# Two-layer sequence kernel: the order of the steps in the loop body, made cyclic

### What does this kernel compute?

```python
x = _layernorm(x + _L0_attn_ref(x, ...))  # linear attention, 16 heads of 8: cumulative sum of k v^T
x = _layernorm(x + _L0_ffn_ref(x, ...))   # fp4 blocks of 16, quantised and back: x, weights, h
                                          # h = silu(gate(x)) * up(x), 352 wide; then down(h)
x = _layernorm(x + _L1_attn_ref(x, ...))  # rotary, causal window of 64, softmax, 16 heads
x = _layernorm(x + _L1_ffn_ref(x, ...))   # ternary weights: silu(w1 x) * (w2 x), 512 wide,
                                          # gelu(h1 .), gelu(h2 .), w3
```

### What does the change do?

The list becomes cyclic: each entry now carries its own shift of the batch, so the start of the list may hold the end of the a stream (shift 0 there, 1 elsewhere) and of the c stream (shift -1). The seam of the loop moves with it, from behind `a_normed2` to ahead of the second matmul layer's first group. The two parts of each half of the first feed-forward's quantiser (`a_quanth`) move from among the second's gate steps (`c_gate`) to among its first hidden steps, the last one over the seam. `b_turnqk` stands behind the first two `a_scores` and no longer ahead of them; `a_norm` stands ahead of `b_score` 0; `d_normed` stands behind `c_hidden` 1, 1; some `d_hidden`, `d_out`, `a_up`, `b_norm` and `c_turn` steps change places too. `body` skips the entries whose batch does not exist. No instruction is added to a batch or taken from it.

```diff
--- before.py
+++ after.py
@@ -287,18 +287,22 @@
 
 
         ORDER = [
-            ("a_turn",), ("a_proj", 0), ("d_hidden", 2, 2, 0), ("b_turn",), ("a_proj", 1), ("b_proj",), ("b_values",),
-            ("d_hidden", 2, 2, 1), ("b_turnqk",), ("a_scores", 0), ("a_scores", 1), ("b_max", 0), ("d_hidden", 2, 3, 0),
-            ("a_scores", 2), ("a_scores", 3), ("b_max", 1), ("d_hidden", 2, 3, 1), ("a_state", 0), ("b_max", 2), ("d_out", 0),
-            ("a_state", 1), ("b_max", 3), ("a_values",), ("d_out", 1), ("b_split",), ("d_norm",), ("a_y", 0), ("b_turnm",),
-            ("a_y", 1), ("b_score", 0), ("a_norm",), ("d_normed",), ("a_normed",), ("a_quant",), ("b_score", 1), ("b_weigh", 0),
-            ("b_score", 2), ("b_weigh", 1), ("b_out", 0), ("a_turnq",), ("b_norm", 0), ("b_weigh", 2), ("b_normed", 0), ("b_out", 1),
-            ("a_gate", 0), ("b_norm", 1), ("a_up", 0), ("a_gate", 1), ("a_up", 1), ("b_normed", 1), ("a_gate", 2), ("c_turn",),
-            ("a_up", 2), ("c_gate", 0), ("a_gate", 3), ("a_up", 3), ("c_gate", 1), ("a_quanth", 0, 0), ("c_gate", 2), ("c_gate", 3),
-            ("c_hidden", 1, 0, 0), ("c_hidden", 1, 0, 1), ("a_quanth", 0, 1), ("c_hidden", 1, 1, 0), ("c_hidden", 1, 1, 1),
-            ("c_hidden", 1, 2, 0), ("a_turnh", 0), ("a_quanth", 1, 0), ("c_hidden", 1, 2, 1), ("c_hidden", 1, 3, 0), ("c_hidden", 1, 3, 1),
-            ("a_quanth", 1, 1), ("c_hidden", 2, 0, 0), ("c_hidden", 2, 0, 1), ("a_turnh", 1), ("c_hidden", 2, 1, 0), ("a_down",),
-            ("c_hidden", 2, 1, 1), ("a_norm2",), ("a_normed2",),
+            (-1, "c_hidden", 2, 0, 0), (0, "a_quanth", 1, 1), (-1, "c_hidden", 2, 0, 1), (0, "a_turnh", 1), (0, "a_down"),
+            (1, "a_turn"), (-1, "c_hidden", 2, 1, 0), (1, "a_proj", 0), (-1, "c_hidden", 2, 1, 1),
+            (-1, "d_hidden", 2, 2, 0), (0, "b_turn"), (1, "a_proj", 1), (0, "a_norm2"), (0, "a_normed2"), (0, "b_proj"),
+            (-1, "d_hidden", 2, 2, 1), (0, "b_values"), (-1, "d_hidden", 2, 3, 0), (1, "a_scores", 0), (1, "a_scores", 1),
+            (0, "b_turnqk"), (1, "a_scores", 2), (1, "a_scores", 3), (0, "b_max", 0), (1, "a_state", 0),
+            (-1, "d_hidden", 2, 3, 1), (0, "b_max", 1), (1, "a_state", 1), (-1, "d_out", 0), (0, "b_max", 2),
+            (1, "a_values"), (-1, "d_out", 1), (0, "b_max", 3), (0, "b_split"), (-1, "d_norm"), (1, "a_y", 0),
+            (1, "a_y", 1), (0, "b_turnm"), (1, "a_norm"), (1, "a_normed"), (1, "a_quant"), (0, "b_score", 0),
+            (0, "b_score", 1), (0, "b_weigh", 0), (0, "b_score", 2), (0, "b_weigh", 1), (0, "b_out", 0), (1, "a_turnq"),
+            (0, "b_norm", 0), (0, "b_weigh", 2), (0, "b_normed", 0), (0, "b_out", 1), (1, "a_gate", 0), (1, "a_up", 0),
+            (0, "b_norm", 1), (1, "a_gate", 1), (0, "b_normed", 1), (1, "a_up", 1), (0, "c_turn"), (1, "a_gate", 2),
+            (1, "a_up", 2), (0, "c_gate", 0), (1, "a_gate", 3), (1, "a_up", 3), (0, "c_gate", 1), (0, "c_gate", 2),
+            (0, "c_gate", 3), (0, "c_hidden", 1, 0, 0), (0, "c_hidden", 1, 0, 1), (0, "c_hidden", 1, 1, 0),
+            (0, "c_hidden", 1, 1, 1), (-1, "d_normed"), (0, "c_hidden", 1, 2, 0), (1, "a_quanth", 0, 0),
+            (0, "c_hidden", 1, 2, 1), (1, "a_quanth", 0, 1), (0, "c_hidden", 1, 3, 0), (0, "c_hidden", 1, 3, 1),
+            (1, "a_turnh", 0), (1, "a_quanth", 1, 0),
         ]
 
         NORM_PARTS = (1, 1, 2, 1)
@@ -314,25 +318,26 @@
 
             return ps[:, :, 0:M * BLOCKS * C].rearrange("p r (m k n) -> p r m k n", m=M, k=BLOCKS)
 
-        BATCH = {"a": 1, "b": 0, "c": 0, "d": -1}
-
-        def body(steps, i, streams="abcd"):
-            for name, *which in ORDER:
-                if name in steps and name[0] in streams:
-                    steps[name](i + BATCH[name[0]], *which)
+        A_STEPS = [step[1:] for step in sorted(ORDER, key=lambda step: -step[0]) if step[1][0] == "a"]
+
+        def body(steps, i):
+            for shift, name, *which in ORDER:
+                idx = i + shift
+                if name in steps and not (isinstance(idx, int) and (idx >= B or idx < (name[0] == "a"))):
+                    steps[name](idx, *which)
 
         def all_bodies(eng, steps):
-            body(steps, 0, "abc")
+            body(steps, 0)
             with eng.Fori(1, B - 1) as i:
                 body(steps, i)
-            body(steps, B - 1, "bcd")
-            body(steps, B, "d")
+            body(steps, B - 1)
+            body(steps, B)
 
         def first_half(steps, j, late):
 
-            at = ORDER.index(("a_quant",)) + 1
-            for name, *which in ORDER[at:] if late else ORDER[:at]:
-                if name in steps and name[0] == "a":
+            at = A_STEPS.index(("a_quant",)) + 1
+            for name, *which in A_STEPS[at:] if late else A_STEPS[:at]:
+                if name in steps:
                     steps[name](j, *which)
 
         def since(eng, s, count):
```

### What did one profiled run look like?

How to read it: one execution, slowest core, us unless ns; L and a number is a source line. 1 busy time by engine, 2 the same in 40 slices (tenths; PEclk the granted TensorE clock), 3 DMA queues, 4 the chain that set the end, 5 groups by cost and what they waited for, 6 DMA issues and landing times.

```text
span 974.5 us, 28616 instructions
## 1 busy us (share of the span) xinstructions
PE 750.7 (77%) x12835; PEld 584.8 (60%) x12835; DVE 527.2 (54%) x1049; ACT 347.4 (36%) x561; POOL 108.5 (11%) x138
## 2 busy tenths in 40 slices
PE   2655577799868986698868987699868896697686
PEld 1542456487746776476746775477746676475565
DVE  4263574565467365565468365565558365565330
ACT  1311234245324433245324533245324533243241
POOL 1000000020111101020111101020101102020112
PEclk9765678889988999889978998999978998899888
DMA  6000000000000000000000000000000000000000
GB/s 197 2 12 1 1 3 14 1 1 2 4 24 0 4 3 25 1 1 3 4 24 0 3 3 25 1 1 3 5 23 0 3 3 14 0 1 2 13 0 11
DMA packets 13496, 10.64 MB, mean 11 GB/s; under 512 B 752, under 2 KB 12096, under 8 KB 13376
## 3 DMA queue, kind: packets, MB, share of 16 engines
q1 hardware_dynamic: 13376, 8.74, 3.0%
HBM read 6.64 MB, written 2.10 MB: 9 GB/s over the span
## 4 chain that ended last, share of the span: by engine, by line
PE 55%; DVE 24%; issue 11%; ACT 5%; POOL 4%; SPq 1%; DMA 0%; POOLq 0%; DVEq 0%; ACTq 0%
PE bank L1126 6%; PE bank L1122 6%; PE bank L1123 5%; PE bank L893 3%; PE bank L1134 3%; PE bank L933 3%; DVE rope_c L754 3%; PE quad L993 3%; PE bank L1073 3%; PE bank L952 2%; PE bank L934 2%; DVE x L656 2%; POOL ln_rs L398 2%; PE quad L834 2%; PE bank L1103 2%
## 5 line engine op out<-in xcount | busy, mean ns | idle before, releaser
L1122 PE MATMUL bank<-hid_f,hh_T 128*128 128x512 f32 x256 | 111.8, 437 | 0.0
L1126 PE MATMUL bank<-hid_f,hh_T 128*128 128x512 f32 x256 | 105.9, 414 | 3.0 <-POOL hid_f L403 3.0
L1123 PE MATMUL bank<-hid_f,hh_T 128*128 128x512 f32 x256 | 105.5, 412 | 0.0
L396 POOL TENSOR_TENSOR ln_ve<-ln_mv,eps 128x4 f32<-128x4 f32 (+1 forms) x40 | 8.0, 199 | 603.4 <-DVE ln_mv L647 603.4
L403 POOL TENSOR_TENSOR hid_f<-shared,hid_f 128x512 fp32r<-128x512 f32 x32 | 43.2, 1349 | 223.9 <-ACT hid_f L528 223.9
L741 DVE TENSOR_REDUCE max_w<-quad 128x16 f32<-128x1536 f32 x32 | 56.1, 1753 | 18.1 <-PE quad L1006 18.1
L1126 PEld LDWEIGHTS bank<-hid_f,hh_T 128*128 128x128 f32 x256 | 51.5, 201 | 18.3 <-POOL hid_f L403 6.4
L1122 PEld LDWEIGHTS bank<-hid_f,hh_T 128*128 128x128 f32 x256 | 52.1, 203 | 12.3 <-ACT shared L532 0.2
L483 ACT ACTIVATE shared_w<-bank 128x352 f32<-128x352 f32 x32 | 14.9, 464 | 122.7 <-PE bank L934 122.7
L1123 PEld LDWEIGHTS bank<-hid_f,hh_T 128*128 128x128 f32 x256 | 52.1, 204 | 10.2
L1103 PE MATMUL bank<-xT_f,w_T 128*128 128x512 f32 x64 | 34.2, 534 | 29.1 <-DVE shared L772 22.4
(11 more groups left out here) (202 smaller groups left out, 1780.1 us busy)
## 6 DMA issues: line engine op xcount, KB each, us to landing
x_in<-in_L_attn_X_dram SPq DMA_DIRECT2D x8, 256.0 KB, 3.0
hh_nat<-in_L_ffn_h_w_dram SPq DMA_DIRECT2D x2, 1024.0 KB
out_dram<-x_out SPq DMA_DIRECT2D x8, 256.0 KB, 2.4
shared_w<-in_L_ffn_w_w_dram SPq DMA_DIRECT2D x2, 256.0 KB
cst<-in_consts_dram SPq DMA_DIRECT2D x1, 436.0 KB, 3.4
x<-in_L_ffn_w_w_dram SPq DMA_DIRECT2D x1, 256.0 KB
yT_w<-in_L_attn_w_attn_dram SPq DMA_DIRECT2D x1, 192.0 KB, 2.9
shared_w<-in_L_ffn_w_down_dram SPq DMA_DIRECT2D x1, 176.0 KB, 3.0
```

Of the source, the lines that this page charges most:

```text
L1122: pe.matmul(ps, w[:, 0, k, :], x[:, 0, k, :], start=(k == 0), stop=False)
L1123: pe.matmul(ps, w[:, 1, k, :], x[:, 0, k, :], start=False, stop=False)
L1126: last = pe.matmul(ps, w[:, 0, k, :], x[:, 1, k, :], start=False, stop=(k == NK - 1))
```

### How long did it take before?

| what | value |
|---|---|
| median of 3 runs | 982.1 us (981.72 to 989.43) |
| the profiled execution | 976.31 us, span 974.5 us, granted TensorE clock 0.88 |
| TensorE (PE) busy | 750.7 us, 77% of the span |
| VectorE (DVE) busy | 527.2 us, 54% |
| ScalarE (ACT) busy | 347.4 us, 36% |
| GpSimd (POOL) busy | 108.5 us, 11% |
| chain that ended last, by engine | PE 55%, DVE 24%, issue 11%, ACT 5%, POOL 4% |

### What was expected?

The limit passes between TensorE and VectorE inside each batch period, so only TensorE's waits for VectorE count: -3.2 + 2.5 - 1.6 - 1.0 = -3.3 us, times seven -23 us, 959 us; stated as 962 us, range 944 to 980.

### Did it help?

Change in run time: -5.6%.

The changed kernel takes 927.6 us (median of four runs, 927.4 to 928.2) against 981.9 us, a ratio of 0.944 (95% interval 0.938 to 0.950): 54 us faster, where 20 us were forecast. The profiled execution took 927.50 us, its span is 925.7 us.

A forecast was written before the change was run, and what follows sets the result against it.

The forecast's parts named there:

- Quantiser part out of the gates: Between two gate products of the second feed-forward: TensorE's wait for VectorE's quantiser half goes, 3.2 us in each of seven periods.
- a slack of 2.5 us: Quantiser's last part ended at 538.95, its transposes ran at 541.46; 3.7 us moved behind the gates makes them 1.2 us late.
- Output product ahead of the first score step: Linear attention's output product no longer waits behind that step on TensorE, so VectorE's norm and quantiser chain starts 1.6 us sooner.
- scores ahead of the turned q and k: Ready score products fill TensorE's 1.3 us wait for rotated q and k; 1.0 us counted, as masks cost VectorE a place.
- The seam: The loop's seam now cuts the quantiser's chain; estimated cost 1.3 us per period, including GpSimd's normalisation beside it.
- GpSimd's part: GpSimd's delayed normalisation running beside the quantiser's chain; shares the estimated 1.3 us cost with the loop's seam.

### Why was the prediction wrong?

The direction was right, and the size was off by more than the range: 962 us were forecast (944 to 980), 927.6 us came.

The main cause of the gain is the order of the first feed-forward's gates, the norm between them and the second feed-forward's turn. With that block alone put into the kernel before, it took 941.2 us in place of 978.3; with it alone put back in the changed kernel, it took 964.9 us in place of 927.6. In the old order VectorE's product gate*up, which frees the bank for the next gate, stood behind the sums of a norm that waits for TensorE, and TensorE waited for it 2.8 us per period, in two waits of 1.7 and 1.1. In the changed kernel with the old block, a wait of 2.0 us came just ahead of the one of 1.7: TensorE was busy for 0.71 us out of 4.45, and the next 13.2 us ran at half clock. That the clock is the larger part there was tested: with the old order kept and only its waits filled with eight useless products per period, the kernel took 928.3 us in place of 964.9, and the stretch's clock was 1.00 in all periods in place of 0.71 to 0.84.

In the kernel before, the waits were not filled; there the split is read from the traces. With the new block alone TensorE's busy time, for the same instructions, fell by 25.5 us of the 40.0 by which the span shrank. For the change as a whole the split is the other way: busy time fell by 13.3 us and idle time by 35.5, and the mean granted clock rose only from 0.88 to 0.889, as the clock fell elsewhere (in one period of the score and weighing stage 0.87 before and 0.69 after).

Point by point:

- **A count of waits, at a fixed clock.** The prediction added up waits that would go or come, and came to -3.3 us per period. It left out the gate block altogether, though the wait for gate*up stood in the profile before with 23.3 us over 17 times, and it priced no wait by what it does to the clock. This is the step that failed: a term put at nothing was worth 37 us by itself. Of the 47.5 us that the old block costs in the changed kernel's gate stretch, 11.9 are idle time and 35.5 are the same instructions running slower.
- **Quantiser part out of the gates: -3.2 us per period.** The wait was read rightly and went. It was worth nothing: moved alone in the kernel before, that part gave 977.8 us, ratio 1.001, and put back in the changed kernel 920.9 us. The prediction let 1.2 us of it come back, at the second transposes, those behind the quantiser's second half, from a slack of 2.5 us read there. When the part was moved alone, 3.7 us per period came back (12.8 to 38.6 us in all), and at the first transposes, behind the first half. There the kernel before had a slack of 3.8 us, but it was TensorE's own lateness: its wait of 3.2 us at the gates and the 5.8 us at half clock behind it. With both gone TensorE came about 7 us sooner and waited for VectorE. In the changed kernel itself the first transposes waited 0.3 to 0.4 us in six periods, the second at most 0.8 us in five and 3.8 and 4.6 us in the other two.
- **Output product ahead of the first score step, and scores ahead of the turned q and k: -1.6 and -1.0 us.** Nothing: with both put back the kernel took 922.9 us, ratio 0.943 against 0.944. The new order saves 9.0 us of waiting for the first quantiser, but the second score step waits 8.6 us longer for the first one's exponential.
- **The seam, as a cost of 1.3 us together with GpSimd's part.** It was a gain: with only the seam moved back the kernel took 937.9 us, 10 us more. The gap itself is long, 3.2 us, but it lies where TensorE would otherwise wait 4.4 us for the quantiser. The profiled executions differ by only 3 us, so the traces do not account for all of the 10. How much GpSimd's delayed normalisation costs was not tried, nor what the moved `d_hidden` and `d_out` steps do.

So the forecast -3.3 us per period stood on terms that gave nothing, and the 7.8 us per period that came (54.3 / 7) are about 5.3 us from a block it did not count and 1.5 us from a term it had with the wrong sign; about 1 us is not placed. The single parts do not add up to the whole exactly: they were measured in different surroundings, and the slow stretches of the clock move.

### What carries over to other kernels?

Where short bursts of TensorE alternate with waits, price a wait by the clock of the work behind it too: look at the granted clock stage by stage, and try useless products in the waits to see what the clock costs there. On an in-order engine, put the instruction that frees another engine's buffer ahead of one that itself waits for that engine. Before counting on a slack between two engines, look whether the late one is late by the very wait that the change removes: here that wait went with the work to the next meeting point.

### What did the runs show of the hardware?

- Short waits came ahead of a long slow stretch. With the old gate block in the changed kernel no single wait there was longer than 2.0 us: one of 2.0 us and one of 1.7 us, with 0.7 us of work between them, stood ahead of 13.2 us at a mean clock of 0.51. In the changed kernel two waits of 2.0 and 1.9 us with 1.9 us of work between them did not lower the clock in six of the seven periods (mean 1.00).
- When work was moved out of a single wait of 3.2 us, the slow clock behind it went too: 5.8 us at 0.50 in the kernel before, 1.00 in the same place without the wait.
- Filling the waits with about 4.8 us of useless products per period (8 of about 0.6 us) made the kernel 37 us faster, though TensorE then worked through 128 more instructions.
- The gap at the loop's seam is no fixed cost. The changed kernel and the one with the quantiser's part put back between the gates run the same TensorE program. The first shows 15.8 us over five times of a gap ahead of the first product behind the seam, which waited for nothing that the profile shows; the second waits there 0.3 to 0.6 us, for ScalarE. In the first, six products ahead of the seam, TensorE had waited 0.3 us for the quantiser; in the second it had not waited there. What fills the gap stays open, and no run tested it.
